# Routing product with rstd as its stationary operand, and an elementwise maximum of k

## What was changed

Four edits. (1) pooled_n goes: route_prod takes the centred means pooled_c, and the routing product's stationary operand, so far a tile of ones, becomes the column rstd read with stride zero over 128 columns; the product stands after two more convolution products. GpSimd makes route_prod ahead of rstd. (2) k_max_part, so far one reduction of 8 values over a stride, becomes three elementwise maxima of 512, 256 and 128 columns. (3) k_diag, a diagonal of 128x128 float32r for a product with ones, goes: k_max_all is one column, the maximum of k_max and memk_max, and the shift is the float32 product of that column with stride zero as stationary operand and the identity. (4) w_first lives in the free end of expert_raw, and the set-up of ones_r and memk_diag goes.

```diff
@@ gpsimd
-            def pooled_normalise(b, p):
-                pool.wait_ge(pooled_c_done, b + 1)
-                pool.wait_ge(rstd_done, b + GAP + 1)
-                nc.gpsimd.tensor_tensor(pooled_n[:, :], pooled_c[:, :], rstd[(p + GAP) % 2][:, 1:2].to_broadcast((128, SP * SP)), ALU.mult).then_inc(pooled_n_done, 1)
             def routing_products(b, p):
-                pool.wait_ge(pooled_n_done, b + 1)
+                pool.wait_ge(pooled_c_done, b + 1)
                 nc.gpsimd.tensor_tensor(route_prod[:, :, :],
                                         rconv_t[:, :].unsqueeze(2).to_broadcast((128, RC, SP * SP)),
-                                        pooled_n[:, :].unsqueeze(1).to_broadcast((128, RC, SP * SP)),
+                                        pooled_c[:, :].unsqueeze(1).to_broadcast((128, RC, SP * SP)),
                                         ALU.mult).then_inc(route_prod_done, 1)
             def step(t, p):
+                do(routing_products, t, p, 4)
                 turn(inverse_deviations, t, p, 1)
-                do(pooled_normalise, t, p, 4)
-                do(routing_products, t, p, 4)
@@ vector
+            def k_halves(b, p):
+                dve.wait_ge(qkv_done, NT * (b + 1))
+                k = qkv[:, :, HID:2 * HID]
+                v.tensor_tensor(k_half[:, :, :], k[:, 0:NT // 2, :], k[:, NT // 2:NT, :], ALU.max).then_inc(k_half_done, 1)
+            def k_quarters(b, p):
+                dve.wait_ge(k_half_done, b + 1)
+                v.tensor_tensor(k_quarter[:, :, :], k_half[:, 0:NT // 4, :], k_half[:, NT // 4:NT // 2, :], ALU.max).then_inc(k_quarter_done, 1)
             def k_partial_max(b, p):
-                v.tensor_reduce(k_max_part[:, :], qkv[:, :, HID:2 * HID].rearrange("p t c -> p c t"), AX.X, ALU.max).then_inc(k_part_done, 1)
+                v.tensor_tensor(k_max_part[:, :], k_quarter[:, 0, :], k_quarter[:, 1, :], ALU.max).then_inc(k_part_done, 1)
-            def k_diagonal(b, p):
-                v.scalar_tensor_tensor(k_diag[:, :], ident[:, :], k_max[:, :], memk_diag[:, :], ALU.mult, ALU.max).then_inc(k_diag_done, 1)
+            def k_maximum_all(b, p):
+                v.tensor_tensor(k_max_all[:, :], k_max[:, :], memk_max[:, :], ALU.max).then_inc(k_max_all_done, 1)
@@ tensor
             def k_shift(b, p):
-                mm(ps_att[:, 0:HID], ones_r[:, :], k_diag[:, :], start=True, stop=True).then_inc(k_shift_ps, 1)
+                mm(ps_att[:, 0:HID], k_max_all[:, :].to_broadcast((128, 128)), ident[:, :], start=True, stop=True).then_inc(k_shift_ps, 1)
             def routing(b, p):
-                pe.wait_ge(gvar_done, b + GAP + 1)
-                mm(ps_stat[:, 0:RF], ones[:, :], route_prod[:, :, :].rearrange("p r s -> p (r s)"),
+                pe.wait_ge(rstd_done, b + GAP + 1)
+                mm(ps_stat[:, 0:RF], rstd[(p + GAP) % 2][:, 1:2].to_broadcast((128, 128)), route_prod[:, :, :].rearrange("p r s -> p (r s)"),
                    start=True, stop=True).then_inc(route_y_ps, 1)
                 do(outputs, t, p, 2)
+                conv(2)
                 do(routing, t, p, 3)
-                conv(4)
+                conv(2)
```

More of the change, by code:

```diff
@@ L77, in attention_condconv_kernel @@
         zeros = sb("zeros", [128, H])
-        ones_r = sb("ones_r", [128, 128], F32R)
         group_avg = sb("group_avg", [128, 128])
@@ L93, in attention_condconv_kernel @@
         memk_max = sb("memk_max", [128, 1])
-        memk_diag = sb("memk_diag", [128, 128])
         memk_t = sb("memk_t", [MEM, HID])
@@ L126, in attention_condconv_kernel @@
         k_max = sb("k_max", [128, 1])
-        k_diag = sb("k_diag", [128, 128], F32R)
+        k_max_all = sb("k_max_all", [128, 1])
+        k_half = sb("k_half", [128, NT // 2, HID])
+        k_quarter = sb("k_quarter", [128, NT // 4, HID])
         k_exp = sb("k_exp", [128, NT, HID])
@@ L149, in attention_condconv_kernel @@
         pooled_c = sb("pooled_c", [128, SP * SP])
-        pooled_n = sb("pooled_n", [128, SP * SP])
         route_prod = sb("route_prod", [128, RC, SP * SP])
@@ L160, in attention_condconv_kernel @@
         gate_n = sb("gate_n", [128, K])
-        w_first = sb("w_first", [128, TAPS * CO])
         w_second = sb("w_second", [128, TAPS * CO])
@@ L173, in attention_condconv_kernel @@
         right_lo = [sb(f"right_lo{p}", [128, H, W], F32R) for p in range(2)]
-        result = [expert_raw[:, :, :].rearrange("o k f -> o (k f)")[:, N * p:N * p + N] for p in range(2)]
+        spare = expert_raw[:, :, :].rearrange("o k f -> o (k f)")
+        result = [spare[:, N * p:N * p + N] for p in range(2)]
+        w_first = spare[:, 2 * N:2 * N + TAPS * CO]
         ps_conv = [psum(f"ps_conv{h}", [128, 512]) for h in range(2)]
@@ L228, in attention_condconv_kernel @@
         k_max_done = sem("k_max_done")
-        k_diag_done = sem("k_diag_done")
+        k_max_all_done = sem("k_max_all_done")
+        k_half_done = sem("k_half_done")
+        k_quarter_done = sem("k_quarter_done")
         k_shift_ps = sem("k_shift_ps")
@@ L261, in attention_condconv_kernel @@
         pooled_c_done = sem("pooled_c_done")
-        pooled_n_done = sem("pooled_n_done")
         route_prod_done = sem("route_prod_done")
@@ L443, in inverse_deviations @@
                     pool.wait_ge(gate_n_done, j - 1 - GAP)
+                    pool.wait_ge(route_y_ps, j - 1 - GAP)
                 c = columns(j)
@@ L484, in rms2, with routing_products @@
                 nc.gpsimd.tensor_tensor(scale2[:, :], ssq2[:, :], minus_half[:, :], ALU.pow).then_inc(scale2_done, 1)
-            def pooled_normalise(b, p):
+            def routing_products(b, p):
                 if not past(b, 1):
@@ L489, in pooled_normalise @@
                 pool.wait_ge(pooled_c_done, b + 1)
-                pool.wait_ge(rstd_done, b + GAP + 1)
-                nc.gpsimd.tensor_tensor(pooled_n[:, :], pooled_c[:, :], rstd[(p + GAP) % 2][:, 1:2].to_broadcast((128, SP * SP)), ALU.mult).then_inc(pooled_n_done, 1)
-            def routing_products(b, p):
-                pool.wait_ge(pooled_n_done, b + 1)
                 if past(b, 1):
@@ L534, in _ @@
         def _(act):
-            act.wait_ge(pool_zeros, 1)
-            nc.scalar.activation(ones_r[:, :], ones[:, :], ACT.Copy).then_inc(setup_act, 1)
             act.wait_ge(setup_dve, 1)
@@ L622, in filters_first @@
                     act.wait_ge(w_second_done, b)
-                nc.scalar.activation(w_first[:, :], experts[:, 0, :], ACT.Copy, scale=gate_n[:, 0:1]).then_inc(w_first_done, 1)
+                nc.scalar.activation(w_first, experts[:, 0, :], ACT.Copy, scale=gate_n[:, 0:1]).then_inc(w_first_done, 1)
             def filters_high(b, p):
@@ L678, in constants @@
                 v.tensor_copy(rconv_t[:, :], ps_y[:, 512:512 + RC]).then_inc(setup_dve, 1)
-                dve.wait_ge(setup_act, 2)
+                dve.wait_ge(setup_act, 1)
                 v.tensor_tensor(wqkv_lo[:, :], wqkv_t[:, :], wqkv_hi[:, :].bitcast(F32), ALU.subtract).then_inc(setup_dve, 1)
@@ L688, in constants @@
                 dve.wait_ge(setup_dve, 3)
-                v.tensor_scalar(memk_diag[:, :], ident[:, :], memk_max[:, :], None, ALU.mult).then_inc(setup_dve, 1)
-                dve.wait_ge(setup_dve, 4)
             def gn1_stats(b, p):
@@ L745, in rms1, with k_partial_max @@
                 v.tensor_scalar(ssq1[:, :], ssq1_sum[:, :], 1.0 / C, NORM_MIN ** 2 / C, ALU.mult, ALU.max).then_inc(ssq1_done, 1)
-            def k_partial_max(b, p):
+            def k_halves(b, p):
                 dve.wait_ge(qkv_done, NT * (b + 1))
                 if past(b, 1):
+                    dve.wait_ge(k_quarter_done, b)
+                k = qkv[:, :, HID:2 * HID]
+                v.tensor_tensor(k_half[:, :, :], k[:, 0:NT // 2, :], k[:, NT // 2:NT, :], ALU.max).then_inc(k_half_done, 1)
+            def k_quarters(b, p):
+                dve.wait_ge(k_half_done, b + 1)
+                if past(b, 1):
+                    dve.wait_ge(k_part_done, b)
+                v.tensor_tensor(k_quarter[:, :, :], k_half[:, 0:NT // 4, :], k_half[:, NT // 4:NT // 2, :], ALU.max).then_inc(k_quarter_done, 1)
+            def k_partial_max(b, p):
+                dve.wait_ge(k_quarter_done, b + 1)
+                if past(b, 1):
                     dve.wait_ge(k_part_ps, b)
-                v.tensor_reduce(k_max_part[:, :], qkv[:, :, HID:2 * HID].rearrange("p t c -> p c t"), AX.X, ALU.max).then_inc(k_part_done, 1)
+                v.tensor_tensor(k_max_part[:, :], k_quarter[:, 0, :], k_quarter[:, 1, :], ALU.max).then_inc(k_part_done, 1)
             def k_maximum(b, p):
@@ L756, in k_maximum @@
                 if past(b, 1):
-                    dve.wait_ge(k_diag_done, b)
+                    dve.wait_ge(k_max_all_done, b)
                 v.tensor_reduce(k_max[:, :], ps_att[:, 0:128], AX.X, ALU.max).then_inc(k_max_done, 1)
-            def k_diagonal(b, p):
+            def k_maximum_all(b, p):
                 dve.wait_ge(k_max_done, b + 1)
```

(14 more changed lines are left out.)

## What the kernel has to compute

```python
x = x + attention(gn(x))     # rmsnorm; q, k, v by w_qkv; softmax of q over a head's 32 features,
                             # of k over the pixels and 4 memory keys; context = k v; out = context q;
                             # product with w_out, bias, rmsnorm
x = x + condconv(gn(x))      # routing, then a 3x3 convolution with the image's own weights

def _route(x, rconv_w, rconv_b, fc_w, fc_b, num_experts):
    pooled = x.reshape(b, c, 4, h // 4, 4, w // 4).mean(axis=(3, 5))
    y = jnp.einsum('bcij,rc->brij', pooled, rconv_w) + rconv_b[None, :, None, None]
    y = jax.nn.relu(y).reshape(b, -1)
    y = jax.nn.relu(y @ fc_w.T + fc_b)
    return jax.nn.sigmoid(y.reshape(b, num_experts, c))
# w = sum over 3 experts of gate[k] * expert_weight[k]; out = conv3x3(x, w)
```

## Baseline

| | before |
|---|---|
| median of 3 runs | 489.87 us |
| the profiled execution's own time | 490.54 us |
| its span in the trace | 488.7 us |
| PE busy | 434.4 us (89%) |
| DVE busy | 384.1 us (79%) |
| ACT busy | 276.9 us (57%) |
| POOL busy | 244.0 us (50%) |
| from 100 to 204 us: PE, DVE, ACT, POOL busy | 100.65, 93.50, 66.56, 59.73 us |
| mean granted clock of TensorE | 0.965 |

### One profiled run, no edit

The page is one execution under the profiler, slowest core; times in us unless marked ns, Lnnn a source line. Parts: engine busy times, 40 slices in busy tenths (PEclk is TensorE's granted clock), DMA queues, the critical chain, the costliest instruction groups (busy, mean ns, idle before and its releaser), DMA issues.

```text
span 488.7 us, 8419 instructions
## 1 busy us (share of the span) xinstructions
PE 434.4 (89%) x2398; PEld 370.8 (76%) x2398; DVE 384.1 (79%) x754; ACT 276.9 (57%) x828; POOL 244.0 (50%) x244
## 2 busy tenths in 40 slices
PE   2649676899999999999999999999999999998786
PEld 1438565788888878888788888888888888877575
DVE  3461488989798979899898979898989888896631
ACT  2354648384857565766748484757575757643110
POOL 4403436565727365554556573827366665433240
PEclk9986969799999999999999999999999999999899
DMA  7202024241607070524334250707070513233511
GB/s 217 118 0 86 3 86 174 85 175 56 246 1 302 1 274 28 196 105 150 151 119 182 77 223 14 286 0 300 1 270 32 189 70 146 114 114 145 213 46 43
DMA packets 18779, 61.53 MB, mean 126 GB/s; under 512 B 2992, under 2 KB 4032, under 8 KB 18752
## 3 DMA queue, kind: packets, MB, share of 16 engines
q1 hardware_dynamic: 18752, 61.21, 33.2%
HBM read 19.29 MB, written 8.39 MB: 57 GB/s over the span
## 4 chain that ended last, share of the span: by engine, by line
PE 57%; issue 15%; DVE 13%; POOL 8%; ACT 5%; POOLq 1%; DMA 1%; DVEq 0%; ACTq 0%
PE ps_conv L1150 26%; PE ps_att L1088 7%; PE ps_qkv L1068 3%; PE ps_qkv L1070 3%; PE ps_qkv L1069 3%; POOL rstd L445 3%; PE ps_qkv L1104 3%; DVE k_diag L764 2%; PE ps_stat L1127 2%; DVE q_max L779 2%; ACT qkv L570 2%; PE ps_qkv L1055 2%; POOL route_prod L498 2%; POOL pooled_n L491 2%; PE ps_att L1086 1%
## 5 line engine op out<-in xcount | busy, mean ns | idle before, releaser
L570 ACT ACTIVATE qkv<-ps_qkv,scale 128x384 f32<-128x384 f32 x128 | 70.4, 583 | 27.6 <-PE ps_qkv L1070 24.6
L476 POOL TENSOR_TENSOR q_exp<-q_exp,q_rsum 128x1024 f32<-128x1024 f32 x16 | 30.6, 1914 | 88.3 <-DVE q_rsum L800 88.3
L508 POOL TENSOR_TENSOR w_lo<-w_full,w_hi 128x1152 fp32r<-128x1152 f32 x16 | 42.5, 2659 | 55.9 <-ACT w_hi L629 39.5
L582 ACT ACTIVATE q_exp<-q_exp 128x1024 f32<-128x1024 f32 x16 | 17.0, 1061 | 68.1 <-DVE q_exp L786 68.1
L1068 PE MATMUL ps_qkv<-wqkv_hi,x_hi 128*128 128x384 f32 x128 | 45.6, 356 | 5.3 <-ACT qkv L570 4.7
L594 ACT ACTIVATE q_t<-ps_qkv 128x512 f32<-128x512 f32 x32 | 19.1, 597 | 49.0 <-PE ps_qkv L1104 49.0
L1069 PE MATMUL ps_qkv<-wqkv_lo,x_hi 128*128 128x384 f32 x128 | 43.9, 343 | 0.0
L1070 PE MATMUL ps_qkv<-wqkv_hi,x_lo 128*128 128x384 f32 x128 | 43.9, 343 | 0.0
L1150 PE MATMUL ps_conv<-left_hi,w_lo 128*128 128x512 f32 (+1 forms) x96 | 41.3, 431 | 0.0
L1150 PE MATMUL ps_conv<-img_hi,w_hi 128*128 128x512 f32 x96 | 38.0, 396 | 3.7 <-POOL w_lo L508 3.7
L466 POOL TENSOR_TENSOR x_lo<-x,x_hi 128x1024 fp32r<-128x1024 f32 x16 | 38.0, 2375 | 6.3 <-ACT x_hi L559 6.3
(11 more groups left out here) (137 smaller groups left out, 1263.5 us busy)
## 6 DMA issues: line engine op xcount, KB each, us to landing
xa<-in_x_dram SPq DMA_DIRECT2D x16, 512.0 KB, 3.8
xb<-in_x_dram SPq DMA_DIRECT2D x16, 512.0 KB, 4.7
out_dram<-expert_raw SPq DMA_DIRECT2D x16, 512.0 KB, 2.9
left_hi<-img_hi SPq DMA_DIRECT2D x16, 511.5 KB, 2.9
right_hi<-img_hi SPq DMA_DIRECT2D x16, 511.5 KB, 3.7
left_lo<-img_lo SPq DMA_DIRECT2D x16, 511.5 KB, 4.3
right_lo<-img_lo SPq DMA_DIRECT2D x16, 511.5 KB, 4.9
expert_raw<-_conv_expert_weight_dram SPq DMA_DIRECT2D x1, 1728.0 KB, 9.2
```

The costliest lines, as they stand in the source:

```text
L476: nc.gpsimd.tensor_tensor(q_exp[:, :, :], q_exp[:, :, :], q_rsum[:, :].unsqueeze(2).to_broadcast((128, NT * HEADS, DH)), ALU.mult).then_in ...
L508: nc.gpsimd.tensor_tensor(w_lo[p][:, :, :].rearrange("p t o -> p (t o)"), w_full[:, :], w_hi[p][:, :, :].bitcast(F32).rearrange("p t o -> ...
L570: nc.scalar.activation(qkv[:, t, 0:QKV], ps_qkv[t % 2][:, 0:QKV], ACT.Copy, scale=scale1[:, t:t + 1]).then_inc(qkv_done, 1)
```

## Timing with the edit

Run time went down by 2.9%.

The changed kernel takes 475.85 us (median of 4 runs, 474.40 to 477.14) beside 489.98 us for the kernel before in 4 runs: a ratio of 0.971, 95% interval 0.9671 to 0.9748, 14.1 us less. The forecast was 484.8 us with a range of 480.0 to 488.8. The profiled execution took 477.04 us, its span is 475.0 us (before: 488.7).

A forecast was written before the change was run, and what follows sets the result against it. It took one loop of TensorE, VectorE, ScalarE and GpSimd to bound the steady stretch: 0.2 us a step over 14 steps, 2.8 us, plus 2 us before the first w_lo and some tenths, about 5 us: 484.8 us, range 480.0 to 488.8.

The forecast's parts named there:

- the routing part brings 0.2 us a step: Before the routing product: the 0.68 us hole closes, but product and route_y come only about 0.2 us earlier.
- the sum: Steady steps: 0.2 + 0.1 - 0.1 = 0.2 us over 14 steps, 2.8 us; early steps 2 us; together about 5 us.
- The charge of 0.46 us for the two products: Ahead of the routing product: four convolution products take 0.92 us, so the two put ahead take 0.46.
- the k part brings next to nothing in a steady step: k maximum: k_max_all, held by w_lo, ends where k_diag did, so this part brings about 0.1 us a step.
- the second pass of the shift's product: k shift: becomes a float32 product of two passes, each 0.12 us, costing about 0.1 us more a step.
- 2 us in the steps before the first w_lo: Four steps before the first w_lo: k chain shortened by perhaps 0.5 us each where on the path, 2 us.
- The way to the slower side: Where the old hole was under 0.46 us, later route_y lengthens the loop; 0.15 us a step gives 492 us; slower chance 0.06.
- the step is a loop through route_y, the filters, w_lo and the k shift: Steady stretch: TensorE, VectorE, ScalarE and GpSimd form one loop, with TensorE holes of 0.68 and 0.49 us a step.
- the routing term: Routing's share of the steady step's gain: product and route_y about 0.2 us earlier, over 14 steps.

## Looking back

### Why the kernel is faster, and where the prediction was wrong

A step is the time from one start of w_lo, GpSimd's part of an image's filters, to the next. The outputs are TensorE's attention products that stand ahead of the routing product; behind that product VectorE makes route_y, and later w_second, from which the filters and w_lo follow.

**The main cause is the routing product's operand.** With that part alone (route_prod from the unscaled means ahead of rstd, rstd as stationary operand, the product two places later) the kernel took 481.66 us, ratio 0.9812 (0.9746 to 0.9878), and a step between the third and the tenth w_lo fell from 26.26 to 25.56 us, out of 25.43 for the whole change. With the product left at its old place it took 478.96 us and a step 25.54. The other part alone (the k maximum by elementwise operations, k_max_all in the place of k_diag, and the shorter set-up) took 486.86 us, ratio 0.9899 (0.9823 to 0.9975), step 26.13. The two ratios multiply to 0.971, the measured one.

**Wrong: the routing part brings 0.2 us a step.** The forecast took TensorE's wait before the routing product, 0.68 us a step, less 0.46 us for the two convolution products put ahead, and gave the routing part 0.2 us a step over 14 steps. With the routing part alone a step measured 0.70 us less between the third and the tenth w_lo, and 0.55 in the mean of the twelve from the second to the fourteenth.

- The largest thing missed is a second wait, which the two products put ahead took away. residual2, VectorE's sum of x and a half of the convolution, stands ahead of w_second and waited for the convolution, 0.09 to 0.23 us in each step from the second w_lo to the twelfth; after the change it waits in none. From route_y to w_second it was 5.69 and 5.79 us in the two kinds of step and is 5.49. With the place alone changed (the kernel before, the routing product behind two of the convolution products) it was 5.50 and a step 0.27 us shorter without route_y waiting less; with the routing part but the product at its old place residual2 still waited. Of the 0.55 us this is 0.26, and it was not in the sum.
- The rest, 0.29 us, is route_y coming earlier, a little more than the 0.2 of the sum. The charge of 0.46 us for the two products was right: with the product at its old place and no wait before it route_y came 2.53 us behind the outputs, with the two products ahead 2.99.
- The mean of 0.68 us is taken over two kinds of step and does not show when the part pays. Up to the tenth w_lo the wait was 1.28 us in one step and 0.46 in the next, because rstd on GpSimd took 1.69 us in one and 0.70 in the other. The routing product stood behind rstd, pooled_n and route_prod and paid for it in full: steps of 26.70 and 25.90 us alternated, and the mean of the wait there was 0.87. Behind the tenth it was 0.28 to 0.35. After the change route_prod is ready before rstd starts, a long rstd by itself still ends in time, and the steps are even, 25.38 to 25.49 us between the third and the tenth w_lo.

Outputs to w_second went from 9.22 us, the mean of the two kinds of step, to 8.49, 0.73 us. That the old order pays for a long rstd shows a second time: with the k part alone three steps late in the run had a long rstd that is short in the kernel before, and took 2.1 us more in all; with the routing part alone two of them had a long rstd too, and took 25.41 and 25.43 us.

The two products ahead give back what they cost, and are not needed for the gain. At the old place route_y comes up to 0.46 us earlier, and VectorE spends most of that waiting for the convolution (0.09 to 0.13 us) and for ScalarE (0.15 us in every other step). After the change it has no wait between route_y and w_second, so that the 8.49 us are 3.00 to route_y and 5.49 of VectorE's own work.

**Right: the k part brings next to nothing in a steady step.** The forecast said that an operation on two SBUF inputs is held until w_lo is over. After the change k_max_all, one column, lasts 1.27 us and ends with w_lo, though it takes 0.16 us at the start where GpSimd is idle; made by a reduction it takes 0.155 us throughout, and then q_exp is the one that is held. A step between the third and the tenth w_lo gains 0.13 us, against 0.1 less 0.1 us for the second pass of the shift's product in the sum. That agrees with the Trainium skill, page "SBUF — State Buffer", section "SBUF: two separate sides", which calls the port pair that VectorE and GpSimd share an exclusive lock, held for a whole instruction by whoever starts first, and names VectorE's operations with two SBUF inputs among the users. It also goes the other way: in all eight kernels a rstd on GpSimd that starts 0.10 to 0.33 us behind img_lo on VectorE takes 1.56 to 1.75 us instead of 0.70 (0.56 for one column), and ends 1.84 to 1.90 us behind img_lo's start, however early it began. One that starts ahead of img_lo, or up to 0.04 us behind it, is short each time; at 0.05 us behind both were seen.

**Wrong: 2 us in the steps before the first w_lo.** The first w_lo starts 6.0 us earlier, at 79.93 and not 85.94. The sum had 0.5 us in each of four steps for the k chain; by the trace it is 0.70 us in each of the first two images (k_max_part's start to k_diag's end 3.70 us, the first elementwise maximum's start to k_max_all's end 3.00), 1.4 us. What it left out is memk_diag, one operation of the set-up, named in the change but priced nowhere. It has one tensor input, took 2.24 us where bias_share of the same size took 0.20, and ended with GpSimd's x_lo. Put back into the changed kernel it made the second gvar 2.5 us later and the first w_lo 3.1 us; the time was 478.75 us, 2.9 us more, in executions that overlap with those of the changed kernel. The Trainium skill, "VectorE: DVE Perf Modes", section "Mode 2×_2P — use both read ports for one tensor", has a tensor_scalar from SBUF to SBUF read its one tensor through both ports; by that rule memk_diag needs the shared pair too. The trace agrees in that it was held, and does not show the ports.

The profiled executions fall into groups by this mark. The first w_lo starts at 84.46 to 86.23 us in the four kernels with memk_diag and the old k chain, at 83.06 with memk_diag and the new chain, and at 78.76 to 80.58 in the three without memk_diag. The spread inside a group, up to 1.8 us, is no merit of an edit.

The rest of the 6.0 us, about 2, goes with TensorE's clock; this share is argued and was not tried by itself. At the start TensorE has long pauses, and the granted clock falls to 0.50, the lower of its two levels (1.2 and 2.4 GHz). Before, a dip caught the contexts of the first image, whose 16 loads took 3.54 us; after, they took 1.86. The clock took as much back one step on: the third image's contexts took 3.53 us after the change and 1.86 before, and from the first to the second w_lo it was 27.99 us and not 26.39. With 1.2 us from the next step, which had a long rstd before, the third w_lo starts 5.6 us earlier.

**The range.** The time lies 4.15 us below its lower end. The way to the slower side, route_y coming later wherever the old hole was under 0.46 us, did occur, but cost nothing. In the four steps behind the tenth w_lo the hole was 0.28 to 0.35 us and route_y came up to 0.11 us later after the change; w_second still came 0.14 to 0.27 us earlier, because residual2 no longer waited. Up to the tenth route_y came earlier, by 0.89 and 0.07 us. That the step is a loop through route_y, the filters, w_lo and the k shift agrees with the steps; the routing term, without residual2's wait, and the set-up, without memk_diag, were mis-sized.

**Left open.** What decides by some hundredths of a microsecond whether rstd or img_lo starts first, in one step and the next, and why rstd stays short behind the tenth w_lo of the kernel before, wasn't tried.

### What to carry to other kernels

Work put ahead of another delays that one, but brings forward whoever waits for the work itself, so both belong in the sum: here the two products put ahead cost route_y 0.46 us and spared residual2 about 0.26. A short operation whose duration jumps (0.70 to 1.69 us here) is being held by another engine and is no fixed cost, and a mean over steps of both kinds hides which of them pay. A scale that comes late can move from a moving operand into the stationary one of a product with ones, which takes all the work behind it off its chain. Work taken from an operation that ends when another engine lets go brought 0.13 us a step here, while one forgotten operation of the set-up, held in this way, made the second gvar 2.5 us later.

### What the runs showed of the hardware

- A hold by the other engine counts as the held operation's own duration, so the busy share hides it: k_max_all, one column, 1.27 us held and 0.155 to 0.16 us free; memk_diag 2.24 and 2.25 us held; rstd on GpSimd, two columns, 1.56 to 1.75 us held and 0.70 free. The held rstd ends 1.84 to 1.90 us behind the start of img_lo, the operation that holds it, so a later start makes it shorter.
- A stationary operand read with stride zero costs nothing more to load: the load (median) for the k shift takes 188 ns and that for the routing product 188, with the tiles of ones it took 187 and 189.
- The maximum of 8 values over a stride took 2.07 us for 1024 columns; three elementwise maxima of 512, 256 and 128 columns take 0.68, 0.43 and 0.29 us, 1.40 together.
- The same pauses of TensorE near the end (2.7 us for w_lo, then 2.6 for route_prod) went with a granted clock down to 0.58 in a stretch of 5 us in one kernel and to 0.74 in another; the last step took 22.10 us in the first and 19.26 in the second.
